# A vision tower's attention 0 reordered, with sums on GpSimd, and attention 3's numerator moved to GpSimd

### What is the reference?

```python
def step(carry, kv):                      # over the 1024 tokens
    p, q, o = carry
    kt, vt = kv
    no = jnp.maximum(o, u + kt)
    A = jnp.exp(o - no)
    E = jnp.exp(u + kt - no)
    y = (A * p + E * vt) / (A * q + E)    # numerator / denominator
    no2 = jnp.maximum(w + o, kt)
    A2 = jnp.exp(w + o - no2)
    E2 = jnp.exp(kt - no2)
    return ((A2 * p + E2 * vt, A2 * q + E2, no2), y)
# then: x = x + (sigmoid(r) * y) @ Wo
```

### What was edited?

In attention 0 the first sums of shifted tokens (`near`, `xs`) go from VectorE to GpSimd. The queries of the first two quarters are copied by ScalarE (heads 0 and 1) and VectorE (heads 2 and 3), those of the last two by ScalarE alone, between groups. TensorE scores the first groups ahead of the values, and in the tail the gathers stand earlier, with fewer fills. In attention 3 GpSimd computes the argument of `a1` and the whole numerator, times the sigmoid, while VectorE computes the denominator and its reciprocal; ScalarE copies the values out of PSUM and makes the sigmoid ahead of the exponentials. The fills under the recurrences go from 43 to 34.

```diff
+        nc.gpsimd.tensor_tensor(near[:], xp[0:C, 4:CUT + 12], xp[0:C, 0:CUT + 8], ALU.add).then_inc(S["near_ready"], 1)
+        pool.wait_ge(S["near_ready"], 1)
+        nc.gpsimd.tensor_tensor(xs[0:C, 0:CUT], near[:, 8:8 + CUT], near[:, 0:CUT], ALU.add).then_inc(S["xs_near"], 1)
...
-        nc.vector.tensor_tensor(near[:], xp[0:C, 4:CUT + 12], xp[0:C, 0:CUT + 8], ALU.add).then_inc(S["near_ready"], 1)
-        dve.wait_ge(S["near_ready"], 1)
-        nc.vector.tensor_tensor(xs[0:C, 0:CUT], near[:, 8:8 + CUT], near[:, 0:CUT], ALU.add).then_inc(S["xs_near"], 1)
-        dve.wait_ge(S["k_psum"], 2)
-        nc.vector.tensor_scalar(kt[:, SMAX + 512:SMAX + 1024], PB[1], w("bk"), None, ALU.add
-                                ).then_inc(S["k_second"], 1)
...
         def queries(part):
-            dve.wait_ge(S["q_psum"], 2)
-            for hd in range(H0):
+            dve.wait_ge(S["q_psum"], 1)
+            for hd in range(H0 // 2, H0):
                 rows = head_rows(hd)
-                ins = nc.vector.tensor_scalar(qd[rows, 16 + 8 * part:24 + 8 * part, hd, :], quarter(TB[1], part)[rows],
+                ins = nc.vector.tensor_scalar(qd[rows, 8 * part:8 * part + 8, hd, :], quarter(TB[0], part)[rows],
                                               DH0 ** -0.5, bq[rows, :], ALU.mult, ALU.add)
-            ins.then_inc(S["q_second"], 1)
+            ins.then_inc(S["q_low"], 1)
...
         queries(0)
+        queries(1)
+        dve.wait_ge(S["k_psum"], 2)
+        nc.vector.tensor_scalar(kt[:, SMAX + 512:SMAX + 1024], PB[1], w("bk"), None, ALU.add
+                                ).then_inc(S["k_second"], 1)
         maximum(0)
-        queries(1)
...
+        queries(0, H0 // 2, S["q_first"])
         act.wait_ge(S["k_psum"], 1)
         nc.scalar.activation(kt[:, SMAX:SMAX + 512], PB[0], ACT.Identity, bias=w("bk")).then_inc(S["k_first"], 1)
-        act.wait_ge(S["q_psum"], 1)
-        for part in range(2):
-            for hd in range(H0):
-                rows = head_rows(hd)
-                ins = nc.scalar.activation(qd[rows, 8 * part:8 * part + 8, hd, :], quarter(TB[0], part)[rows], ACT.Identity,
-                                           bias=bq[rows, :], scale=DH0 ** -0.5)
-            ins.then_inc(S["q_first"], 1)
+        queries(1, H0 // 2, S["q_first"])
...
-            if n == 0:
+            if n == 1:
                 values(0)
                 values(1)
-            if n == 1:
-                values(2)
+            if n == 2:
+                queries(2, H0, S["q_second"])
+            if n == 4:
+                queries(3, H0, S["q_second"])
             if n >= 4:
                 own_heads(n - 4)
-            if 0 <= n - 2 < LAST:
+            if n in (3, 4, 5):
+                weights(n - 3)
+            if n == 3:
+                values(2)
+            if 5 <= n < NG + 1:
                 weights(n - 2)
-            if n == NG + 1:
+            if n == NG:
...
+        product(TB[0], "wq", rows_of(0), 0, True, S["q_psum"])
+        product(PB[0], "wk", rows_of(1), 0, False, S["k_psum"])
+        product(PB[1], "wk", rows_of(1), 1, False, S["k_psum"])
+        product(TB[1], "wq", rows_of(0), 1, True, S["q_psum"])
...
-        pe.wait_ge(S["xs_near"], 1)
-        values(0)
         pe.wait_ge(S["k_first"], 1)
         score(0)
         score(1)
+        pe.wait_ge(S["xs_near"], 1)
+        values(0)
+        score(2)
         values(1)
-        pe.wait_ge(S["q_first"], 2)
+        score(3)
         pe.wait_ge(S["xs_far"], 1)
         values(2)
-        for n in range(1, NG):
-            if n == 2:
-                fill(nc, mem, PB[0], 4)
-            if n >= 2:
-                turn(n - 2)
+        turn(0)
+        for n in range(3, NG):
+            turn(n - 2)
             if n + 1 < NG:
                 score(n + 1)
-            if n == 1:
+            if n == 5:
                 pe.wait_ge(S["q_second"], 2)
                 values(3)
-            if n == 3:
-                pe.wait_ge(S["v_scalar"], 3)
-                pe.wait_ge(S["v_vector"], 1)
-            if n >= 3:
-                value(n - 3)
+            value(n - 3)
             if n >= 5:
                 gather(n - 5)
-        fill(nc, mem, PB[0], 2)
+        gather(3)
+        fill(nc, mem, PB[0], 1)
         turn(LAST - 1)
         value(LAST - 2)
-        fill(nc, mem, PB[1], 1)
+        gather(4)
         turn(LAST)
-        gather(3)
         value(LAST - 1)
+        gather(5)
         value(LAST)
-        gather(4)
-        gather(5)
-        fill(nc, mem, SB[0], 2)
+        fill(nc, mem, SB[0], 1)
         gather(LAST - 1)
-        fill(nc, mem, SB[0], 2)
+        fill(nc, mem, SB[0], 1)
         gather(LAST)
         fill(nc, mem, SB[0], 2)
...
+        pool.wait_ge(S["topped"], 1)
+        nc.gpsimd.tensor_tensor(a1[:], o[:, ahead], top[:], ALU.subtract).then_inc(S["logs"], 1)
+        pool.wait_ge(S["v_kept"], 1)
+        pool.wait_ge(S["exps"], 3)
+        nc.gpsimd.tensor_tensor(num[:], e1[:], value, ALU.mult).then_inc(S["summing"], 1)
+        pool.wait_ge(S["exps"], 4)
+        pool.wait_ge(S["scanned"], 1)
+        nc.gpsimd.tensor_tensor(h2[:], a1[:], p[:, ahead], ALU.mult).then_inc(S["summing"], 1)
+        pool.wait_ge(S["summing"], 2)
+        nc.gpsimd.tensor_tensor(num[:], num[:], h2[:], ALU.add).then_inc(S["summing"], 1)
+        pool.wait_ge(S["summing"], 3)
+        pool.wait_ge(S["sr_ready"], 2)
+        nc.gpsimd.tensor_tensor(num[:], num[:], sr[:], ALU.mult).then_inc(S["summing"], 1)
...
-        n = step(nc.vector.scalar_tensor_tensor(top[:], K, wu[:, 1:2], o[:, ahead], ALU.add, ALU.max))
-        dve.wait_ge(S["wkv"], n)
-        nc.vector.tensor_tensor(a1[:], o[:, ahead], top[:], ALU.subtract).then_inc(S["logs"], 1)
-        nc.vector.scalar_tensor_tensor(e1[:], K, wu[:, 1:2], top[:], ALU.add, ALU.subtract).then_inc(S["logs"], 1)
+        nc.vector.scalar_tensor_tensor(top[:], K, wu[:, 1:2], o[:, ahead], ALU.add, ALU.max).then_inc(S["topped"], 1)
+        dve.wait_ge(S["topped"], 1)
+        nc.vector.scalar_tensor_tensor(e1[:], K, wu[:, 1:2], top[:], ALU.add, ALU.subtract).then_inc(S["e1_log"], 1)
...
         dve.wait_ge(S["exps"], 4)
         dve.wait_ge(S["wkv"], q1)
         d = step(nc.vector.tensor_tensor(den[:], a1[:], q[:, ahead], ALU.mult))
-        dve.wait_ge(S["wkv"], p1)
-        step(nc.vector.tensor_tensor(num[:], a1[:], p[:, ahead], ALU.mult))
-        n = step(nc.vector.tensor_tensor(ev[:], e1[:], VALUE, ALU.mult))
         dve.wait_ge(S["wkv"], d)
         d = step(nc.vector.tensor_tensor(den[:], den[:], e1[:], ALU.add))
-        dve.wait_ge(S["wkv"], n)
-        n = step(nc.vector.tensor_tensor(num[:], num[:], ev[:], ALU.add))
         dve.wait_ge(S["wkv"], d)
         d = step(nc.vector.reciprocal(den[:], den[:]))
         dve.wait_ge(S["wkv"], d)
-        n = step(nc.vector.scalar_tensor_tensor(num[:], num[:], 0.5, den[:], ALU.mult, ALU.mult))
-        dve.wait_ge(S["wkv"], n)
-        dve.wait_ge(S["sr_ready"], 1)
+        dve.wait_ge(S["summing"], 4)
         for r in range(2):
             for half in range(2):
-                ins = nc.vector.scalar_tensor_tensor(
-                    bank_half(sy, half, rows_of(r)), in_halves(sr, half, r), 1.0,
-                    in_halves(num, half, r), ALU.add, ALU.mult)
+                ins = nc.vector.tensor_tensor(bank_half(sy, half, rows_of(r)), in_halves(den, half, r),
+                                              in_halves(num, half, r), ALU.mult)
             ins.then_inc(S["sy_ready"], 1)
...
-        for n, log in enumerate((a2, e2, a1, e1)):
+        act.wait_ge(S["kvr"], 2)
+        nc.scalar.activation(value, VALUE, ACT.Copy).then_inc(S["v_kept"], 1)
+        act.wait_ge(S["kvr"], 3)
+        nc.scalar.activation(sr[:], R, ACT.Tanh, scale=0.5).then_inc(S["sr_ready"], 1)
+        act.wait_ge(S["sr_ready"], 1)
+        nc.scalar.activation(sr[:], sr[:], ACT.Copy, scale=0.5, bias=0.5).then_inc(S["sr_ready"], 1)
+        for n, log in enumerate((a2, e2)):
             act.wait_ge(S["logs"], n + 1)
             nc.scalar.activation(log[:], log[:], ACT.Exp).then_inc(S["exps"], 1)
-        act.wait_ge(S["kvr"], 3)
-        nc.scalar.activation(sr[:], R, ACT.Tanh, scale=0.5).then_inc(S["sr_ready"], 1)
+        act.wait_ge(S["e1_log"], 1)
+        nc.scalar.activation(e1[:], e1[:], ACT.Exp).then_inc(S["exps"], 1)
+        act.wait_ge(S["logs"], 3)
+        nc.scalar.activation(a1[:], a1[:], ACT.Exp).then_inc(S["exps"], 1)
...
-        fill(nc, mem, UP[3], 43)
+        fill(nc, mem, UP[3], 34)
```

More of the change, by code:

```diff
@@ L1463, in stage_attn0 @@
     S = open_sems(nc, mem, stage, LN_SEMS + (
-        "turned", "xp_even", "xp_odd", "near_ready", "far_ready", "xs_near", "xs_far", "q_psum", "k_psum", "q_first", "q_second", "k_first",
+        "turned", "xp_even", "xp_odd", "near_ready", "far_ready", "xs_near", "xs_far", "q_psum", "k_psum", "q_first", "q_low", "q_second", "k_first",
```

(64 more changed lines are left out.)

### What did one profiled run look like?

How to read it: one execution, slowest core, us unless ns; L and a number is a source line. 1 busy time by engine, 2 the same in 40 slices (tenths; PEclk the granted TensorE clock), 3 DMA queues, 4 the chain that set the end, 5 groups by cost and what they waited for, 6 DMA issues and landing times.

```text
span 332.6 us, 4781 instructions; the slowest of 8 cores (328.3 to 332.6 us)
## 1 busy us (share of the span) xinstructions
PE 299.0 (90%) x1766; PEld 193.3 (58%) x1766; DVE 172.3 (52%) x597; ACT 152.4 (46%) x295; POOL 52.9 (16%) x68
## 2 busy tenths in 40 slices
PE   4999989998958999999976799999998998998992
PEld 3566989885436767333352567623336787786530
DVE  0067889436544547411174566531129998472445
ACT  2054758435234323666653555666646320266140
POOL 9203134411002000002400000002232000100031
PEclk9989999999989999999999999999999999899798
DMA  7997000000000000000000000000000000000001
GB/s 185 292 325 275 7 1 2 0 2 0 3 1 0 2 0 1 2 0 1 2 0 0 0 2 0 3 0 2 0 0 3 0 0 3 0 0 2 0 0 32
DMA packets 5417, 9.55 MB, mean 29 GB/s; under 512 B 2065, under 2 KB 4369, under 8 KB 5138
## 3 DMA queue, kind: packets, MB, share of 16 engines
q1 hardware_dynamic: 3762, 8.07, 7.8%
q10 hardware_dynamic: 1632, 1.18, 1.6%
HBM read 8.98 MB, written 0.26 MB: 28 GB/s over the span
## 4 chain that ended last, share of the span: by engine, by line
PE 46%; DVE 15%; ACT 4%; issue 3%; POOL 2%; DVEq 0%; ACTq 0%
PE banks L224 10%; PE banks L526 9%; PE banks L785 7%; PE banks L985 4%; ACT attn_room L1088 3%; PE banks L1129 2%; DVE attn_room L1892 2%; PE banks L801 2%; PE banks L1139 2%; POOL h L704 2%; DVE moe_room L714 2%; DVE bs L163 1%; PE banks L974 1%; DVE attn_room L1942 1%; PE banks L400 1%
## 5 line engine op out<-in xcount | busy, mean ns | idle before, releaser
L224 PE MATMUL banks<-zeros 128*128 128x256 f32 x356 | 90.8, 409 | 3.5 <-PEq L237 2.6
L224 PEld LDWEIGHTS banks<-zeros 128*128 128x128 f32 x356 | 70.2, 203 | 18.5 <-issue 5.6
L746 ACT ACTIVATE moe_room<-banks,img_moe 128x1024 f32<-128x1024 f32 x32 | 34.1, 1111 | 19.1 <-PE banks L526 18.9
L526 PE MATMUL banks<-moe_room,img_moe 64*128 64x512 f32 x136 | 34.3, 617 | 2.3 <-DVE moe_room L415 1.6
L714 DVE TENSOR_TENSOR moe_room<-banks,moe_room 128x1024 f32<-128x1024 f32 (+1 forms) x10 | 10.0, 1005 | 50.5 <-PE banks L801 45.0
L704 POOL TENSOR_TENSOR h<-h,moe_room 128x512 f32<-128x512 f32 x12 | 15.3, 1272 | 129.7 <-DVE moe_room L714 129.2
L785 PE MATMUL banks<-moe_room,img_moe 128*64 128x512 f32 x128 | 31.0, 605 | 0.8 <-ACT moe_room L746 0.8
L217 ACT ACT_TABLE_LOAD x17 | 21.8, 1283 | 3.6 <-PEq L237 3.3
L526 PEld LDWEIGHTS banks<-moe_room,img_moe 64*128 64x128 f32 x136 | 11.5, 186 | 18.9 <-ACT moe_room L746 9.4
L203 ACT ACTIVATE ve<-mv,eps 128x4 f32<-128x4 f32 x20 | 5.9, 297 | 34.2 <-DVE mv L167 34.2
L785 PEld LDWEIGHTS banks<-moe_room,img_moe 128*64 128x64 f32 x128 | 7.8, 136 | 19.8 <-issue 14.0
(11 more groups left out here) (298 smaller groups left out, 478.6 us busy)
## 6 DMA issues: line engine op xcount, KB each, us to landing
img_moe<-image_moe SPq DMA_DIRECT2D x2, 1582.0 KB, 20.1
img_moe<-image_moe SPq DMA_DIRECT2D x1, 937.0 KB, 22.1
img_moe<-image_moe SPq DMA_DIRECT2D x1, 710.0 KB, 12.7
raw<-x ACTq DMA_DIRECT2D x2, 256.0 KB, 8.0
raw<-x SPq DMA_DIRECT2D x2, 256.0 KB, 8.5
img_attn<-image_attn SPq DMA_DIRECT2D x1, 451.0 KB, 21.4
img_attn<-image_attn SPq DMA_DIRECT2D x1, 434.0 KB, 11.4
img_attn<-image_attn SPq DMA_DIRECT2D x1, 385.0 KB, 14.6
```

The lines of the kernel that those rows point to most:

```text
L224: nc.tensor.matmul(bank[:, 0:256], mem.zeros[:, 0:128], mem.zeros[:], start=True, stop=True)
L526: last = nc.tensor.matmul(banks[:, 512 * r:512 * r + 512], w1[rows_of(r), 128 * chunk:128 * chunk + 128], xt[rows_of(r), 0:512], start=Tru ...
L746: nc.scalar.activation(hid[:, n % RING], HB[n % 2][:], ACT.Relu if relu else ACT.Gelu, bias=b1[:, chunk:chunk + 1]).then_inc(S["hid_ready" ...
```

### How fast was the old version?

| | before |
|---|---|
| times of three runs | 334.42, 357.91, 360.23 us (median 357.91) |
| the profiled execution | 334.43 us |
| its span, slowest core (core 2) | 332.6 us |
| spans of the 8 cores | 328.3 to 332.6 us |
| TensorE busy, fills among it | 299.0 us (90%) |
| fills (L224) | 90.8 us in 356 |
| VectorE busy | 172.3 us (52%) |
| ScalarE busy | 152.4 us (46%) |
| GpSimd busy | 52.9 us (16%) |
| attention 0, first product of queries to last output product | 29.2 to 72.1 us |
| attention 3, first scan to the last pass of `sy` | 258.9 to 280.4 us |

### Did it help?

The edit cost 5.0% of the run time.

The changed kernel is slower: against the kernel before its time has the ratio 1.050, with a 95% interval of 1.036 to 1.064. The three executions of it that the ratio counts took 349.28, 350.22 and 353.01 us, those of the kernel before 334.02 and 334.42 us. (Some executions of either kernel, as the 357.91 and 360.23 us ahead of the prediction, show one die with a lower clock and a longer time; the ratios here leave them out.) The forecast was 328.1 us, 324 to 333.

A forecast was written before the change was run, and what follows sets the result against it. No engine was held full; the order of dependent steps set the time, on VectorE in attention 3 and between VectorE, ScalarE and TensorE in attention 0. 2.5 + 1.6 + 2.2 = 6.3 us off 334.4 gave 328.1 us, range 324 to 333.

The forecast's parts named there:

- the sum: Whole kernel: 2.5 us from attention 3, 1.6 and 2.2 from attention 0, together 6.3 us off 334.4.
- Earlier gathers and fewer multiplications of zeros take 2.2 us off attention 0's tail.: Attention 0's tail: of 4.3 us between the last value product's end and the last gather's, 2.2 would go.
- The first score starts 1.4 us earlier, and 1.6 us are kept by the last group.: Attention 0: first score about 1.4 us earlier; after 1.9 us more ScalarE query passes in the loop, 1.6 counted.
- Attention 3 gains 2.5 us, with GpSimd ending last, 5.2 us behind the last scan.: Attention 3: GpSimd's three passes, 5.1 us, outlast VectorE's 4.5 us after the last scan; 2.5 us gained.
- Its two parts, 2.0 and 0.6: Attention 3: the end after the last scan moves from 7.2 to 5.2 us; a1's argument pass saves 0.6 us.
- The rival of the prediction: Attention 3: GpSimd slows VectorE, costing 8.8 us against 3.1 gained; 340 us; chance 0.04 of over 2% slower.
- Behind attention 3's recurrence nothing changes,: After attention 3's recurrence: no gain or loss was counted, the terms covering only attention 0 and attention 3.

### Why was the prediction wrong?

The main cause is the granted clock of TensorE, for which the sum had no term. The change takes 8 multiplications of zeros out of attention 0 and makes TensorE wait 2.1 us for ScalarE in the loop and 1.8 us for GpSimd at its end (1.4 us on one core). Its clock then falls from 2.4 to 1.2 GHz, on seven cores once for some 24 us, on the eighth twice, for 10 and 21 us. From the first exponential of attention 0 to the start of attention 1 the median core took 62.1 us before and 73.9 us after. With 13 multiplications of zeros added to the changed kernel, one wait added and one moved so that they ran where TensorE had waited, the clock stayed at 2.4 GHz and it was 65.1 us: 8.8 of the 11.8 us came back, and the ratio to the kernel before went from 1.050 to 1.014.

Point by point:

- *Earlier gathers and fewer multiplications of zeros take 2.2 us off attention 0's tail.* This step failed twice. The zeros were counted as time on the chain alone. With the same 8 taken out of the kernel before they do save 1.8 us, but only on the one core of eight whose clock held; the other seven lost 2.8 to 5.5 us against that core up to the output product of attention 0, and 3.6 to 4.5 more in the next stage. And the gathers, the products that put the heads together, were moved ahead of the turns of the last two groups' weights, which set the end: each gather needs a selection from GpSimd and copies from ScalarE, and TensorE took its list in order: the masked weights of the seventh group were ready at 59.21 us, and their turn came at 61.17, behind a gather (with the zeros added, core 3). With the zeros added and the clock at 2.4 GHz, putting back the old tail took the stretch from the first exponential to the output product from 37.9 to 35.8 us. So the new order costs 2.0 us (some of it in 5 multiplications of zeros that the old tail has fewer) where 2.2 were to be gained.
- *The first score starts 1.4 us earlier, and 1.6 us are kept by the last group.* The first score started 0.9 us earlier and the first exponential 1.0; the score now waits for the keys, which ScalarE copies behind two query passes. With the zeros added and the old tail, the way from the first exponential to the output product took 0.8 us longer than before and the next stage 0.1, so about 0.1 us was kept. A batch of four query passes, 1.89 us, stands in ScalarE's list ahead of the weights that TensorE waits for; that VectorE is freed doesn't help a loop in which ScalarE is late.
- *Attention 3 gains 2.5 us, with GpSimd ending last, 5.2 us behind the last scan.* (Its two parts, 2.0 and 0.6, make 2.6.) The five VectorE passes, 3.1 us, did leave the chain, but the wait was another: GpSimd ended 4.7 us behind the last scan and VectorE's reciprocal 5.6 us, so VectorE still set the end. From the first scan to the product with Wo 21.5 us became 20.4, so 1.1 us was gained. Beside GpSimd three VectorE instructions were stretched: two scans from 2.33 to 3.35 us together, for which the sum had no term, and the denominator's addition from 0.69 to 1.46, in all 1.8 us. The rival of the prediction had named this contention, but priced it at 8.8 us.
- *Behind attention 3's recurrence nothing changes,* as the sum has no term for it. It did. With 34 multiplications of zeros under the recurrences instead of 43 TensorE was idle for 4.0 us instead of 1.3 ahead of the product with Wo, and behind it ran at the lower clock: 17.0 instead of 14.1 us to the first update of h. With attention 3's part of the change alone and 42 multiplications of zeros it was 14.1 us again, and that kernel is 0.6% (0.4 to 0.9%) faster than the one before, of which the 1.1 us of attention 3 are about half.

On the clock the Trainium skill, "TensorE: Matmul & The Clock Gate", Part 1, states that "the default state is throttled, and activity releases the throttle". The runs agree in part: added multiplications of zeros kept the higher level, and the same products took 1.04 us there and 1.78 to 1.88 at the lower one; but the lower one lasted some 24 us with TensorE's busy time full, so the release came late here. The same section says that the number of matmuls ahead of the rise varies from run to run of one kernel; here, with the 8 multiplications of zeros taken out of the kernel before, it was the fall that differed between eight cores with one program, seven falling and one not.

On the stretched instructions the Trainium skill, "SBUF — State Buffer", "Who interferes with whom", says that a VectorE instruction with two SBUF inputs contends with a GpSimd one that reads SBUF. The trace agrees: the addition issued at 287.30 us ended 0.54 us after a GpSimd pass that ran from 286.69 to 288.22 us, much as if it had started only then.

What stays open: the stretch from attention 1 to attention 3 took 164.1 us after and 161.8 before. Single cores of the kernel before ranged from 161.2 to 163.7, and no run isolated this; dips of the clock fall in other places there from core to core. Nor is it settled which of the missing zeros and which of the two waits makes the clock fall; the missing zeros alone did it on seven cores of eight, in one execution, and the waits alone weren't run.

### What carries over to other kernels?

Before taking a multiplication of zeros that fills a wait (a filler) out, or letting TensorE wait longer, look at the granted clock of the stretch and at how much TensorE works there: 8 fillers here cost 1.8 us, and without them seven cores of eight took 6 to 10 us longer than the one whose clock held. When work is moved to another engine, ask what stands behind it in that engine's list, and don't place a product that waits for two engines ahead of one that sets the end. If a chain that was covered by fillers gets shorter, cut the fillers to the measured end of the chain, not below.

### What was unexpected of the hardware?

- The clock of seven cores was at 0.50 for some 24 us although TensorE was busy by the records (6.00 of 6.00 us in each stretch from 66 to 84 us; the ends of matmuls are modelled in them, so short waits can be hidden). It had gone down behind a single wait of 1.8 us; in the kernel before with 8 multiplications of zeros fewer it went down at the end of 14 us in which no wait was above 0.3 us (core 0).
- Two cores with the same instructions and the same busy time up to 60 us (10.92 and 17.11 us on one, 10.93 and 17.12 on the other) came out at clock 1.00 and 0.50, so the busy time didn't tell which of them would fall.
- A GpSimd pass of 512 columns took 1.26 us while VectorE did a reciprocal (3.35 us, as in the kernel before), and 1.53 to 1.98 us beside scans and passes of VectorE with two inputs in SBUF.
